# A decoder layer on eight cores: how far ahead the first weight units are asked for

## What was changed

The distance in the stream between a unit and the one whose use releases its request is no longer always 8. It is 3 for units 3 to 5, 4 for units 6 to 8, 5 for 9 to 11, 6 for 12 to 14, 7 for 15 to 17, and 8 from unit 18 on. Units 0 to 2 are asked for at once. The ring, the order of the stream and everything else stay.

```diff
 RING = 8
+
+FIRST_LEAD = 3
...
-                if n >= RING:
-                    sp.wait_ge(unit_used, n - RING + 1)
+                lead = min(RING, FIRST_LEAD + max(0, n - FIRST_LEAD) // FIRST_LEAD)
+                if n >= lead:
+                    sp.wait_ge(unit_used, n - lead + 1)
```

## The computation

```python
x = _layernorm(x + _L0_attn_ref(x, qkv_w, out_w, gate_w, norm_w))
x = _layernorm(x + _L0_xattn_ref(x, ctx, ctx, pos, mask, Wq, Wk, Wv, Wo))
x = _layernorm(x + _L0_ffn_ref(x, w_gate, w_up, w_down, scales))
# _L0_attn_ref, per block of 32 rows and per head:
qkv = jax.nn.silu(hidden_states @ qkv_w.T)
scores = einsum('bhnd,bhmd->bhnm', cq, ck) * diag_decay
# carried from block to block:
kv_next = kv * block_decay + einsum('bhnd,bhne->bhde', ck * k_decay, cv)
...
return (gate * normed) @ out_w.T
```

## The kernel as it stood

| | |
|---|---|
| measured time | 273.69 us (273.69 to 274.24) |
| the profiled execution's own time | 272.59 us |
| span of its slowest core (the cores: 265.8 to 270.8) | 270.8 us |
| TensorE matmuls busy | 255.5 us (94%) |
| VectorE busy | 220.5 us (81%) |
| ScalarE busy | 194.3 us (72%) |
| moved by DMA | 72.93 MB, mean 269 GB/s |

### Profiler output for the unedited kernel

How to read it: one execution, slowest core, us unless ns; L and a number is a source line. 1 busy time by engine, 2 the same in 40 slices (tenths; PEclk the granted TensorE clock), 3 DMA queues, 4 the chain that set the end, 5 groups by cost and what they waited for, 6 DMA issues and landing times.

```text
span 270.8 us, 3486 instructions; the slowest of 8 cores (265.8 to 270.8 us)
## 1 busy us (share of the span) xinstructions
PE 255.5 (94%) x1213; PEld 198.1 (73%) x1213; DVE 220.5 (81%) x300; ACT 194.3 (72%) x333; POOL 7.0 (3%) x12
## 2 busy tenths in 40 slices
PE   5789699999999999999999999989999999999991
PEld 3347588888888888888888766757677777668981
DVE  1125689898997969979997688999899995699955
ACT  1796878794977949779796667477897434879630
POOL 0000000001430000000000000000000000000000
PEclk9999799999999999999999999999999999999999
DMA  5999999999999999999999959977286866383001
GB/s 60 337 290 326 345 338 345 341 334 335 333 346 332 346 333 323 345 339 342 330 349 329 338 225 311 355 244 271 102 311 224 272 219 229 109 310 116 2 0 39
DMA packets 12577, 72.93 MB, mean 269 GB/s; under 512 B 1792, under 2 KB 2304, under 8 KB 4624
## 3 DMA queue, kind: packets, MB, share of 16 engines
q1 hardware_dynamic: 11952, 72.29, 79.4%
q10 hardware_dynamic: 576, 0.35, 0.8%
q0 software_dynamic: 32, 0.07, 0.1%
HBM read 72.44 MB, written 0.26 MB: 268 GB/s over the span
## 4 chain that ended last, share of the span: by engine, by line
PE 76%; DVE 9%; DMA 6%; ACT 3%; SPq 3%; issue 2%; DVEq 0%; ACTq 0%
PE proj L1037 44%; PE acc L1037 15%; PE turned_ps L1126 7%; DMA raw<-weights 6%; DVE w_lo L671 4%; PE y_ps L1160 3%; SPq L382 3%; PE scores_ps L1148 2%; ACT w_hi L429 2%; PE y_ps L1239 2%; PE scores_ps L1224 2%; DVE pb L916 1%; DVE neg_max L910 1%; DVE x_res L954 1%; ACT pb L578 1%
## 5 line engine op out<-in xcount | busy, mean ns | idle before, releaser
L671 DVE TENSOR_TENSOR w_lo<-raw,w_hi 128x1024 fp32r<-128x1024 f32 (+2 forms) x120 | 138.9, 1202 | 15.4 <-ACT w_hi L429 15.3
L429 ACT ACTIVATE w_hi<-raw 128x1024 fp32r<-128x1024 f32 (+2 forms) x120 | 118.4, 1041 | 4.8 <-DMA raw<-weights 3.7
L1037 PE MATMUL proj<-w_hi,x_hi 128*128 128x512 f32 (+1 forms) x172 | 73.4, 427 | 1.8 <-DVE w_lo L671 1.5
L1037 PE MATMUL proj<-w_lo,x_hi 128*128 128x512 f32 (+1 forms) x172 | 67.6, 393 | 0.0
L1037 PE MATMUL proj<-w_hi,x_lo 128*128 128x512 f32 (+1 forms) x172 | 53.2, 390 | 0.0
L1037 PEld LDWEIGHTS proj<-w_hi,x_hi 128*128 128x128 f32 x172 | 32.8, 191 | 9.1 <-issue 2.5
L1037 PEld LDWEIGHTS proj<-w_lo,x_hi 128*128 128x128 f32 x172 | 32.9, 191 | 6.7 <-issue 1.4
L1037 PEld LDWEIGHTS proj<-w_hi,x_lo 128*128 128x128 f32 x172 | 32.5, 189 | 7.2
L578 ACT ACTIVATE pb<-pb,neg_max 128x128 f32<-128x128 f32 x32 | 12.5, 392 | 10.1 <-DVE neg_max L910 10.1
L455 ACT ACTIVATE squares<-y_ps 128x512 f32<-128x512 f32 x8 | 4.8, 596 | 18.6 <-PE y_ps L1160 18.6
L1037 PE MATMUL proj<-raw,x_raw 128*128 128x512 f32 x24 | 13.4, 720 | 3.1 <-DMA x_raw<-x_t 3.1
(11 more groups left out here) (160 smaller groups left out, 363.5 us busy)
## 6 DMA issues: line engine op xcount, KB each, us to landing
raw<-weights SPq DMA_DIRECT2D x56, 1024.0 KB, 11.6
raw<-ffn_weights SPq DMA_DIRECT2D x6, 1024.0 KB, 5.4
raw<-weights SPq DMA_DIRECT2D x8, 256.0 KB, 8.0
raw<-weights SPq DMA_DIRECT2D x4, 512.0 KB, 12.5
raw<-ffn_weights SPq DMA_DIRECT2D x2, 704.0 KB, 4.1
raw<-ffn_weights SPq DMA_DIRECT2D x1, 768.0 KB, 4.2
x_raw<-x_t ACTq DMA_DIRECT2D x1, 256.0 KB, 7.5
ctx_raw<-ctx_t SPq DMA_DIRECT2D x1, 256.0 KB, 10.9
```

Of the source, the lines that this page charges most:

```text
L429: nc.scalar.activation(dst, src, ACT.Copy).then_inc(hi_done, 1)
L671: nc.vector.tensor_tensor(slot_rows(w_lo, n, rows), src, slot_rows(w_hi, n, rows).bitcast(FP32), ALU.subtract).then_inc(lo_done, 1)
L1037: ins = nc.tensor.matmul(bank, left, right, start=(first and m == 0), stop=(last and m == len(high + low) - 1))
```

## Measured

Slower: a run takes 0.72% more time than it did.

The kernel became slower: 275.47 us (median of 5 runs, 274.87 to 276.58) against 273.69 us before; the ratio is 1.0072, 95% interval 1.0048 to 1.0097. The profiled execution took 274.87 us, its slowest core (core 4) 273.1 us. Where a few executions are disturbed by a low clock on one die, they are left out of all times and ratios here.

The account below looks back on a forecast made before the run. The prediction took weight arrival to bound the kernel up to about 31 us, then TensorE. A front gain of 2.4 to 4.0 us, about half given back as waits, made 273.7 - 1.8 = 271.9 us, between 269.8 and 274.4.

Parts of the forecast that it names:

- units 3 and 4 would land earlier: Early weights: unit 3 lands near 20 us instead of after 21.1, unit 4 at 23.2 us, 2.4 us before 25.59.
- A gain of 2.4 to 4.0 us: At the front: 2.4 us from unit 4 landing earlier, up to another 1.6 us from faster matmuls in the next product.
- a higher clock: Product starting near 28.4 us: shorter idle time keeps the clock up, 12 matmuls take 2.75 instead of 4.35 us.
- Unit 5 landed near 27.7 us: Weights of group 1: unit 5 follows unit 4, expected at 23.2 us, and lands near 27.7 us.
- the 5.2 us that the prediction took for a landing: Time from request to landing of a lone request late in the kernel, applied to unit 4 asked for at 18 us.
- An empty queue of 2 us: Between request and data of units 4 and 5 the queue is empty for about 2 us, set against the gain.
- half of the gain given back: Between 35 and 80 us waits on w_lo return about half of the front gain, leaving 1.8 us.
- lost transfer time is hardly made up: After the front TensorE takes about 3.2 us a unit and the queue 3.1, so the queue hardly catches up.
- an empty queue of 3 to 4 us: Slower case: queue empty 3 to 4 us, TensorE behind it in groups 1 to 3, 275.0 us; chance of slower 0.22.
- Waits on w_lo: Between 35 and 80 us, with data 2 us later, these waits give back about half of the gain.
- TensorE's clock: Slower case, groups 1 to 3: TensorE falls behind the queue and its clock drops again, 275.0 us; chance of slower 0.22.

## Looking back

### Why the prediction was wrong

The forecast was a faster kernel, 271.9 us; it is slower, 275.47 us. **The main cause:** a unit (1 MB of weights) is now asked for so late that the DMA queue has too little work. At a distance of three, units 5 and 6 are asked for only after TensorE has used unit 2. In the slowest core of the profiled execution that was at 23.48 us, the queue had been empty since 22 us, and it moved nothing until about 25.6 us. In the mean of the cores it had moved 1.5 MB less by 45 us than before (267 against 300 GB/s). The weights of the second group of heads (group 1, units 4 to 7) and those behind them land late, and the stretch from the first to the second `y_ps` (the product of values and scores that ends each group) grew from 17.2 to 21.1 us, while only 0.8 us were gained ahead of it (means of 8 cores). With the distances of units 5 to 17 alone changed, the kernel took 275.46 us (ratio 1.0075), the whole loss; with units 3 and 4 alone changed, 272.48 us (0.9945).

- **That units 3 and 4 would land earlier: right.** Unit 4 was expected at 23.2 us. In the slowest core it landed at 25.57 us before and was asked for at 16.55 us after, 6.0 us from landing, so it was there by 22.6 us. The conversion of its weights on ScalarE (the split) started on the landing before, at 25.59 us, and at 23.98 us after, without a wait for data.
- **A gain of 2.4 to 4.0 us from that: too large.** It was 0.8 us (20.6 to 19.9 us from the first product to the first `y_ps`). The products of v and gate and the chain scores, `probs`, `y_ps` stay between the landing and the next product, so only TensorE's wait for `probs` shrank, from 2.2 to 0.8 us in the slowest cores. Up to 1.6 us of it were to come from a higher clock, read off the slowest core before; it alone of the eight ran group 1's first product at the lower clock, and the other seven took 17.0 to 17.2 us from the first to the second `y_ps`. After the change the slowest core ran v's product at the lower clock (granted clock 0.62 in 18 to 22 us) and part of group 1's (0.75 in 34 to 38 us).
- **Unit 5 landed near 27.7 us: the step that failed.** Its split could start only at 30.12 us. With the 5.2 us that the prediction took for a landing, 27.7 us means a request near 22.5 us; it came at 23.48 us, right ahead of unit 6, and landed 6.6 us later (unit 6: 10.7 us after its own request). The 5.2 us were those of a request late in the kernel. Part of the later request is this core's lower clock: the product of unit 2 took 4.61 us, the next one 2.75 us. Six of the eight cores ran it at the full clock and asked for unit 5 at 20.9 to 23.4 us, and their stretch from the first to the second `y_ps` grew all the same, to 19.7 to 21.8 us. In the slowest core the first bytes came 2.2 us after the request; on core 3 of the same execution it was 0.9 us, and with the request of unit 5 alone made late 1.0 us in the slowest core. The Trainium skill, "DMA: Bandwidth & Descriptors", section "Latency and other measured facts", gives about 0.6 us to the first byte on the path that SyncE's requests take; the traces here show more, and the traces decide.
- **An empty queue of 2 us, half of the gain given back: mis-sized.** In the slowest core the queue was empty for some 3.5 us, and in the mean of the cores it lost 4.4 us of work by 45 us (1.5 MB at 337 GB/s). The forecast did hold that lost transfer time is hardly made up, which is right, and named an empty queue of 3 to 4 us with 275.0 us as the way to the other side. That is nearly what happened, but not all of it in one hole: cores 0, 5 and 6 moved 311 to 353 GB/s in 20 to 30 us and only 206 to 256 in 30 to 35 us, and their stretch grew to 19.7 to 21.8 us as well.
- **Waits on w_lo (the part of a converted unit that VectorE makes) between 35 and 80 us: mostly the wrong place.** ScalarE splits a unit before it reads out an earlier product, so a late unit holds up results that need no weights: `gate` and `y_ps` behind unit 5 (in the slowest core a wait of 4.14 us on ScalarE, and 1.73 us on TensorE for `z`, which is made from the two), and `q_t` later (0.5 to 2.6 us on TensorE ahead of the scores of group 1). From the second `y_ps` on the kernel costs 222.8 us against 222.6: the loss ends by about 50 us, and nothing goes on to 80 us.
- **TensorE's clock is not the cause.** With added matmuls that kept TensorE busy in its waits, all eight cores had a granted clock of 1.00 in 30 to 48 us, and the stretch from the first to the second `y_ps` still took 21.0 us, of which up to 0.8 us may be the matmuls themselves (an estimate). Without them the lower clock is some 0.4 us of the 3.9 us (an estimate from the about 3 us that three cores, and before one, ran at it).

That late requests are the cost, not one particular unit, is shown three times. With unit 5 alone late the kernel took 274.35 and 275.83 us, against 273.17 us beside it. With units 3 to 5 asked for at once and the growing distance from unit 6 on, the hole moved to 30 to 40 us (172 GB/s in the slowest core) and the ratio was 1.0167. With a staircase that begins at five the queue of the slowest core stayed at 333 GB/s or more in 20 to 40 us and the ratio was 0.9991. Why the kernel with the later hole loses more than the change itself is not settled. Its mean clock was the lowest, 0.9862 against 0.9909 for the kernel before beside it; and its hole fell on the four cores that start late (21.2 to 23.0 us from the first to the second `y_ps`) and nearly spared the other four (17.0 to 18.3 us), while the time is that of the slowest core.

### What to carry to other kernels

Holding back prefetch lets the first transfers land earlier, and can pay a little as long as the queue stays fed: two held-back units gave 0.5%, a distance growing from five nothing (ratio 0.9991). Before setting such a distance, ask at what time the use that releases each request ends, the serial end of a group included, and whether the queue still has work until 1 to 2 us after that (the first bytes took 0.9 to 2.2 us here); where transfers and TensorE take almost the same time per unit (3.1 and 3.2 us here), what the queue fails to move is not made up before it is felt. A landing time read late in the kernel is no measure for a request early in it. An engine that converts weights ahead of reading results out turns a late weight into a wait of everything behind it.

### What the runs showed of the hardware beyond that

With eight 1 MB requests in flight a single one takes 20 us and more (22.8 us to landing for one of 18 to 20 us), and with only half a unit ahead of it 6.0 us; yet the queue's rate with five or more in flight is the same 333 to 342 GB/s. A request to an empty queue took 2.2 us to its first bytes on one core (core 4, above) and 0.9 us on another of the same execution (core 3: its request, then the windows); what decides between the two is open.

```profile
23.03 0.33 SPq L385 DMA_DIRECT2D raw<-weights  x1
...
22.10:23.90 1.80, 1.80 (x11) 1.54 (x10) 0.43 (x1) 0.87 (x2) 0.00 (x0) 0.97 0.00 0
23.90:24.10 0.20, 0.20 (x2) 0.15 (x2) 0.20 (x1) 0.20 (x1) 0.00 (x0) 1.00 0.18 41
```

With the distances short from unit 6 on, the cores split in two: those whose x came at 7.0 to 7.5 us took 17.0 to 18.3 us from the first to the second `y_ps`, those with x at 8.6 to 8.9 us took 21.2 to 23.0 us. Before the change both kinds of core took 17.0 to 17.2 us, but for one that ran part of it at the lower clock (18.6). So a start of little more than 1 us later was paid with about 4 us. That each request follows TensorE's own progress would explain it, but no run separates it from the clock: the four late cores also ran part of this stretch at the lower clock (granted clock 0.79 in 44 to 52 us, so some 3 us at half speed, up to 1.7 us of the 4: an estimate), and the other four did not.
